# First loads as five slices of one array, value weights' split and last maxima of the first half placed earlier

## The diff under test

The small constants, x, the four context chunks and the three weights become one array in DRAM and one tile `front`, laid out in the order: constants and x | chunk 0, wk | wq, chunk 1 | wv, chunk 2 | chunk 3. Five loads take these five slices (before: eight loads). The second load's row is 4 KB a partition, the third's and fourth's 5.5 KB; the rows of wk, wq, wv and chunk 0 were 2 KB. A wait for wk or chunk 0 is now a wait for both, and likewise for the others. The remaining constants stay in one load after them. DVE makes the low part of wv before the low part of K(0, 1) and K(1, 1), not between them. PE takes M(0, 3) before V(10), not after it, and DVE reduces it before it makes the low part of K(1, 3); the waits of MB and S for that low part are moved to the second half. The dummy matmuls go from 16 to 12 and from 3 to 2.

```diff
+C_CTX[0] = C_X + D
+C_WK = C_CTX[0] + DC * EDGES[1]
+C_WQ = C_WK + DC * D
+C_CTX[1] = C_WQ + DC * D
+C_WV = C_CTX[1] + DC * (EDGES[2] - EDGES[1])
+C_CTX[2] = C_WV + DC * D
+C_CTX[3] = C_CTX[2] + DC * (EDGES[3] - EDGES[2])
+C_FRONT = C_CTX[3] + DC * (T - EDGES[3])
+FRONT = (0, C_CTX[0], C_WQ, C_WV, C_CTX[3], C_FRONT)
...
-    order += M(0, 1) + V(3, 4) + K(2) + M(1, 1) + V(5, 6, 7, 8) + M(0, 2) + K(3) + V(9, 10) + M(0, 3)
-    order += V(11, 12) + [("MB", 0)]
+    order += M(0, 1) + V(3, 4) + K(2) + M(1, 1) + V(5, 6, 7, 8) + M(0, 2) + K(3) + V(9) + M(0, 3)
+    order += V(10, 11, 12) + [("MB", 0)]
...
+        ctx_loaded = [keys_loaded, queries_loaded, values_loaded, last_loaded]
...
-            sp.dma_start(const[:, 0:C_FIRST], io["table"][:, 0:C_FIRST]).then_inc(first_loaded, 16)
-            load_context(0)
-            sp.dma_start(wk[:].rearrange("p c n -> p (c n)"), io["wk"]).then_inc(wk_loaded, 16)
-            sp.dma_start(wq[:].rearrange("p c n -> p (c n)"), io["wq"]).then_inc(wq_loaded, 16)
-            load_context(1)
-            sp.dma_start(wv[:].rearrange("p c n -> p (c n)"), io["wv"]).then_inc(wv_loaded, 16)
-            load_context(2)
-            load_context(3)
-            sp.dma_start(const[:, C_FIRST:C_END], io["table"][:, C_FIRST:C_END]).then_inc(const_loaded, 16)
+            for i, loaded in enumerate(front_loaded):
+                at = slice(FRONT[i], FRONT[i + 1])
+                sp.dma_start(front[:, at], io["front"][:, at]).then_inc(loaded, 16)
+            sp.dma_start(const[:], io["table"]).then_inc(const_loaded, 16)
...
-            keep_clock(16, what=warm)
+            keep_clock(12, what=warm)
...
                 if c == 0:
                     pe.wait_ge(identr_ready, 1)
-                    pe.wait_ge(klo_ready, DC * NCH)
+                pe.wait_ge(klo_ready, DC * NCH - 1 + c)
...
+                if p == 0:
+                    pe.wait_ge(klo_ready, DC * NCH - 1 + c)
                 if s == 0:
-                    pe.wait_ge(klo_ready, DC * NCH)
...
-                    keep_clock(3, what=warm)
+                    keep_clock(2, what=warm)
...
                 if item[0] == "K":
-                    keep_k_lo(*item[1:])
+                    if item != ("K", 1, NCH - 1):
+                        keep_k_lo(*item[1:])
                     if item == ("K", 1, 0):
                         split_lo(1)
-                    elif item == ("K", 0, 1):
                         dve.wait_ge(vhi_ready, 1)
-                        dve.tensor_tensor(w_lo[:, :, D:2 * D], wv[:], w_hi[:, :, D:2 * D].bitcast(F32),
+                        dve.tensor_tensor(w_lo[:, :, D:2 * D], wv, w_hi[:, :, D:2 * D].bitcast(F32),
                                           ALU.subtract).then_inc(vlo_ready, 1)
...
                 elif item[0] == "M":
                     for f in range(2):
                         keep_max(*item[1:], f)
+                    if item == ("M", 0, NCH - 1):
+                        keep_k_lo(1, NCH - 1)
```

More of the change, by code:

```diff
@@ L52 @@
 C_X = C_BK + DC
-C_FIRST = C_X + D
-C_ROPE = C_FIRST
+C_CTX = [0] * NCH
+C_CTX[0] = C_X + D
[7 more added lines that the diff above has]
+FRONT = (0, C_CTX[0], C_WQ, C_WV, C_CTX[3], C_FRONT)
+C_ROPE = 0
 C_RANK = C_ROPE + 4 * DH
@@ L72, in rope_table, with first_constants @@
     return np.stack([np.stack([cos, cos], -1), np.stack([-sin, sin], -1)], 1).reshape(NQ, 2 * DH)
+def first_constants():
+    c = np.zeros((P, C_BQ), np.float32)
+    c[:, C_IDENT:C_HEAD] = np.eye(P)
+    c[:, C_HEAD:C_EPS] = np.arange(P)[:, None] // DH == np.arange(HC)[None, :]
+    c[:, C_EPS:C_BQ] = [LN_EPS, RMS_EPS * LN_EPS, RMS_EPS]
+    return c
 def shape_constants():
-    row = np.arange(P)
     two = lambda a: np.concatenate([a, a], 0)
     c = np.zeros((P, C_SHAPE), np.float32)
-    c[:, C_IDENT:C_HEAD] = np.eye(P)
-    c[:, C_HEAD:C_EPS] = row[:, None] // DH == np.arange(HC)[None, :]
     c[:, C_ROPE:C_RANK] = two(np.concatenate([rope_table(1e6), rope_table(1e4)], 1))
@@ L84, in shape_constants @@
     c[:, C_MASK:C_FOLD] = two(np.where(np.arange(NQ)[None, :] >= np.arange(NQ)[:, None], 0.0, NEG))
-    c[:, C_EPS:C_BQ] = [LN_EPS, RMS_EPS * LN_EPS, RMS_EPS]
     c[:, C_FOLD:C_SHAPE] = two(np.eye(NQ))
@@ L139, in perceiver @@
         const = sb("const", [P, C_END])
-        ident = const[:, C_IDENT:C_HEAD]
-        x_in, bo_row = const[:, C_X:C_FIRST], const[:, C_BO:C_END]
+        front = sb("front", [P, C_FRONT])
+        ident = front[:, C_IDENT:C_HEAD]
+        x_in, bo_row = front[:, C_X:C_X + D], const[:, C_BO:C_END]
         x_bo = sb("x_bo", [P, D])
@@ L145, in perceiver @@
         xn_t = sb("xn_t", [P, DC, NQ])
-        wq = sb("wq", [P, DC, D])
-        wk, wv = (sb(n, [P, DC, D]) for n in ("wk", "wv"))
+        wq, wk, wv = (front[:, at:at + DC * D].rearrange("p (c n) -> p c n", c=DC) for at in (C_WQ, C_WK, C_WV))
         w_hi, w_lo = (sb(n, [P, DC, 2 * D], F32R) for n in ("w_hi", "w_lo"))
         wo_pad = sb("wo_pad", [P, 4, DM])
-        bq_col, bk_col, bv_col = const[:, C_BQ:C_BK], const[:, C_BK:C_X], const[:, C_BV:C_NORM]
-        raw = sb("raw", [P, DC * T])
+        bq_col, bk_col, bv_col = front[:, C_BQ:C_BK], front[:, C_BK:C_X], const[:, C_BV:C_NORM]
         ctx_hi, ctx_lo = (sb(n, [P, DC, TP], F32R) for n in ("ctx_hi", "ctx_lo"))
@@ L183, in perceiver @@
         x1 = sb("x1", [P, D])
-        free, taken = raw, [0]
+        free, taken = front[:, C_CTX[1]:C_FRONT], [0]
         def over_raw(r, n):
@@ L215, in perceiver @@
         xt_ps, q_ps = bank[4], bank[5]
-        first_loaded, const_loaded, wq_loaded, wk_loaded, wv_loaded = (
-            sem(n) for n in ("first_loaded", "const_loaded", "wq_loaded", "wk_loaded", "wv_loaded"))
-        ctx_loaded = [sem(f"ctx_loaded{n}") for n in range(NCH)]
+        first_loaded, keys_loaded, queries_loaded, values_loaded, last_loaded = front_loaded = [
+            sem(n) for n in ("first_loaded", "keys_loaded", "queries_loaded", "values_loaded", "last_loaded")]
+        ctx_loaded = [keys_loaded, queries_loaded, values_loaded, last_loaded]
+        const_loaded = sem("const_loaded")
         wo_loaded = sem("wo_loaded")
@@ L266, in raw_part @@
         def raw_part(n):
-            at = slice(DC * EDGES[n], DC * EDGES[n] + DC * width(n, real=True))
-            return at, raw[:, at].rearrange("p (c t) -> p c t", c=DC)
+            return front[:, C_CTX[n]:C_CTX[n] + DC * width(n, real=True)].rearrange("p (c t) -> p c t", c=DC)
         def max_banks(c, n, f):
@@ L279, in _ @@
         def _(sp):
-            def load_context(n):
-                at = raw_part(n)[0]
-                sp.dma_start(raw[:, at], io["ctx_t"][:, at]).then_inc(ctx_loaded[n], 16)
-            sp.dma_start(const[:, 0:C_FIRST], io["table"][:, 0:C_FIRST]).then_inc(first_loaded, 16)
-            load_context(0)
-            sp.dma_start(wk[:].rearrange("p c n -> p (c n)"), io["wk"]).then_inc(wk_loaded, 16)
-            sp.dma_start(wq[:].rearrange("p c n -> p (c n)"), io["wq"]).then_inc(wq_loaded, 16)
-            load_context(1)
-            sp.dma_start(wv[:].rearrange("p c n -> p (c n)"), io["wv"]).then_inc(wv_loaded, 16)
-            load_context(2)
-            load_context(3)
-            sp.dma_start(const[:, C_FIRST:C_END], io["table"][:, C_FIRST:C_END]).then_inc(const_loaded, 16)
+            for i, loaded in enumerate(front_loaded):
+                at = slice(FRONT[i], FRONT[i + 1])
+                sp.dma_start(front[:, at], io["front"][:, at]).then_inc(loaded, 16)
+            sp.dma_start(const[:], io["table"]).then_inc(const_loaded, 16)
             sp.dma_start(wo_pad[:, :, 0:D], io["wo"].rearrange("p (j n) -> p j n", j=4)).then_inc(wo_loaded, 16)
@@ L315, in split_lo @@
                 pool.wait_ge(hi_ready, n + 1)
-                pool.tensor_tensor(ctx_lo[:, e, c], raw_part(n)[1][:, e], ctx_hi[:, e, c].bitcast(F32),
+                pool.tensor_tensor(ctx_lo[:, e, c], raw_part(n)[:, e], ctx_hi[:, e, c].bitcast(F32),
                                    ALU.subtract).then_inc((lo0_ready, lo1_ready)[e], 1)
@@ L322, in spread_queries @@
                 pool.tensor_tensor(dst[:, c], src[:, c, :].bitcast(F32).unsqueeze(1).to_broadcast([P, HC, NQ]),
-                                   const[:, C_HEAD:C_EPS].unsqueeze(2).to_broadcast([P, HC, NQ]),
+                                   front[:, C_HEAD:C_EPS].unsqueeze(2).to_broadcast([P, HC, NQ]),
                                    ALU.mult).then_inc(qbd_ready, 1)
@@ L421, in project_q @@
                 pe.wait_ge(xt_ready, 1)
-                pe.wait_ge(wq_loaded, 16)
+                pe.wait_ge(queries_loaded, 16)
                 for c in range(DC):
@@ L711, in inv_sqrt @@
                 act.activation(out, log, ACT.Exp, scale=-0.5).then_inc(ready, 1)
-            eps = lambda i, r: const[0:r, C_EPS + i:C_EPS + i + 1]
+            eps = lambda i, r: front[0:r, C_EPS + i:C_EPS + i + 1]
             def split_hi(n):
@@ L717, in split_hi @@
                 act.wait_ge(ctx_loaded[n], 16)
```

(33 more changed lines are left out.)

## The program it belongs to

```python
x = x + _L0_xattn_ref(_layernorm(x, axis=-1), ctx_1024, ctx_1024, Wq, bq, Wk, bk, Wv, bv, Wo, bo)
# inside, D_MODEL = 256, NUM_HEADS = 16, D_K = 16:
qh = _split_heads(q @ Wq + bq)
kh = _split_heads(k @ Wk + bk)
vh = _split_heads(v @ Wv + bv)
scores = jnp.einsum('bhsd,bhtd->bhst', qh, kh) / np.sqrt(D_K)
attn = jax.nn.softmax(scores, axis=-1)
out = jnp.einsum('bhst,bhtd->bhsd', attn, vh)
return out.transpose(0, 2, 1, 3).reshape(B, S, D_MODEL) @ Wo + bo
```

## The kernel as it stood

| what | before |
|---|---|
| time, median of 3 runs | 95.37 us |
| the profiled execution's own time | 95.33 us |
| its span in the profile (slowest core, 6) | 93.5 us |
| spans of the 8 cores | 92.6 to 93.5 us |
| busy, share of span: PE, DVE, ACT, POOL | 91%, 45%, 45%, 39% |
| PE in the chain that ended last | 67% |
| granted clock, all slices | 9 or more tenths |
| GB/s in the first eight slices of 2.34 us | 33, 192, 224, 320, 261, 262, 291, 371 |
| DMA packets under 2 KB, under 8 KB, all | 1760, 2912, 3051 |

### Its profile

One profiled execution on the slowest core, in us unless ns is written; L12 is line 12 of the kernel. 1 busy time (PEld: TensorE's weight loads), 2 busy tenths in 40 slices (PEclk: granted clock), 3 DMA queues, 4 the chain that ended last, 5 costly groups with the idle time before them and its releaser, 6 DMA issues.

```text
span 93.5 us, 2465 instructions; the slowest of 8 cores (92.6 to 93.5 us)
## 1 busy us (share of the span) xinstructions
PE 85.0 (91%) x1044; PEld 57.8 (62%) x1044; DVE 42.1 (45%) x100; ACT 41.9 (45%) x93; POOL 36.7 (39%) x57
## 2 busy tenths in 40 slices
PE   5997787999999969899999999999989999999970
PEld 2334655879789859777778888753535363535420
DVE  0216457883679592044493080064522343225910
ACT  5220747704452664967537566603731272124020
POOL 3130095899700008998999980000400240012000
PEclk9999999999999999999999999999999999999999
DMA  1989999999700000000000000000000000000001
GB/s 33 192 224 320 261 262 291 371 372 308 266 28 0 0 0 0 7 0 7 0 7 4 7 4 7 0 0 7 0 0 0 0 4 0 7 0 0 0 0 28
DMA packets 3051, 7.05 MB, mean 75 GB/s; under 512 B 280, under 2 KB 1760, under 8 KB 2912
## 3 DMA queue, kind: packets, MB, share of 16 engines
q1 hardware_dynamic: 3040, 6.90, 24.9%
HBM read 6.83 MB, written 0.07 MB: 74 GB/s over the span
## 4 chain that ended last, share of the span: by engine, by line
PE 67%; DVE 13%; DMA 6%; ACT 5%; issue 2%; POOL 1%; SPq 1%; DVEq 0%
PE banks L508 11%; PE banks L459 9%; PE banks L533 7%; PE banks L445 7%; DMA wk<-wk_dram 6%; PE banks L473 5%; PE banks L407 4%; PE banks L684 4%; DVE maxima L898 3%; PE banks L518 3%; PE banks L667 2%; PE banks L656 2%; PE banks L620 2%; PE banks L485 1%; POOL ctx_lo L316 1%
## 5 line engine op out<-in xcount | busy, mean ns | idle before, releaser
L898 DVE TENSOR_REDUCE maxima<-banks 128x2 f32<-128x896 f32 (+2 forms) x16 | 15.3, 988 | 8.0 <-PE banks L473 8.0
L780 ACT ACTIVATE probs<-banks 128x1024 f32<-128x1024 f32 (+1 forms) x14 | 13.5, 963 | 7.6 <-PE banks L518 7.6
L407 PE MATMUL banks<-ident_b 128*128 128x512 bf16 x38 | 11.1, 382 | 0.0
L316 POOL TENSOR_TENSOR ctx_lo<-raw,ctx_hi 128x448 fp32r<-128x448 f32 (+2 forms) x6 | 6.0, 1020 | 8.9 <-ACT ctx_hi L718 8.9
L733 ACT ACTIVATE k_hi<-banks,const 128x448 fp32r<-128x448 f32 (+2 forms) x8 | 4.8, 596 | 9.7 <-PE banks L445 9.7
L533 PE MATMUL banks<-probs,v 128*17 128x64 f32 (+1 forms) x416 | 8.3, 220 | 0.3 <-ACT probs L780 0.3
L459 PE MATMUL banks<-w_hi,ctx_hi 128*128 128x256 f32 (+1 forms) x26 | 7.8, 300 | 0.6 <-DVE w_lo L920 0.6
L885 DVE SCALAR_TENSOR_TENSOR k_lo<-banks,const,k_hi 128x448 fp32r<-128x448 f32 (+2 forms) x8 | 5.1, 636 | 6.0 <-ACT k_hi L733 6.0
L533 PEld LDWEIGHTS banks<-probs,v 128*17 128x17 f32 (+1 forms) x416 | 6.1, 97 | 2.3 <-issue 1.3
L407 PE MATMUL banks<-warm 128*128 128x512 bf16 x19 | 6.6, 514 | 1.0 <-DVE warm L861 1.0
L459 PE MATMUL banks<-w_lo,ctx_hi 128*128 128x256 f32 (+1 forms) x26 | 7.3, 282 | 0.0
(11 more groups left out here) (174 smaller groups left out, 163.1 us busy)
## 6 DMA issues: line engine op xcount, KB each, us to landing
ew<-expert_w_dram SPq DMA_DIRECT2D x1, 2048.0 KB, 15.1
raw<-ctx_t_dram SPq DMA_DIRECT2D x2, 448.0 KB, 8.1
wo_pad<-wo_dram SPq DMA_DIRECT2D x1, 512.0 KB, 11.8
raw<-ctx_t_dram SPq DMA_DIRECT2D x1, 449.0 KB, 10.5
lqkv<-l_wqkv_dram SPq DMA_DIRECT2D x1, 384.0 KB, 10.9
raw<-ctx_t_dram SPq DMA_DIRECT2D x1, 256.0 KB, 4.3
wk<-wk_dram SPq DMA_DIRECT2D x1, 256.0 KB, 5.9
wq<-wq_dram SPq DMA_DIRECT2D x1, 256.0 KB, 6.3
```

What stands on the lines that cost most here:

```text
L316: pool.tensor_tensor(ctx_lo[:, e, c], raw_part(n)[1][:, e], ctx_hi[:, e, c].bitcast(F32), ALU.subtract).then_inc((lo0_ready, lo1_ready)[e], 1)
L407: pe.matmul(idle, what[:], what[:].unsqueeze(1).to_broadcast([P, 4, P]), start=True, stop=True)
L780: act.activation(probs[s % PR][0:r, :, 0:n].rearrange("p h t i q -> p h t (i q)"), s_bank[0:r, s % SC * 2:s % SC * 2 + 2, 0:n * HALF * NQ] ...
L898: dve.tensor_reduce(maxima[:, c, 2 * f:2 * f + 2, n], max_banks(c, n, f)[:, :, 0:width(n, real=True)], AX.X, ALU.max).then_inc(m_taken, 1)
```

## Timing with the edit

Run time went up by 1.9%.

The changed kernel took 97.11 us (median of 4 runs, 96.70 to 97.93); the kernel before took 95.38 us beside it. The ratio is 1.0193, with a 95% interval of 1.0127 to 1.0259: slower by 1.2 to 2.7%, about 1.8 us. The profiled execution took 97.08 us, its slowest core (2) has a span of 95.3 us.

What follows compares the result with a forecast made beforehand. PE's chain was taken to set the end, held up by wk's load, wv's low part and the last maxima: 0.8 + 0.6 + 0.65 = 2.05 us, so 95.37 - 2.05 = 93.3 us, range 92.6 to 94.3 us.

Steps and rivals of the forecast that it cites:

- First loads: Before PE's first keys: chunk 0 and wk in one issue with longer rows land earlier, net gain 0.8 us.
- I estimate that both land 1.0 us earlier.: Chunk 0 and wk, joined in one load issued about 0.45 us sooner with rows twice as long, land 1.0 us earlier.
- The query weights come with chunk 1 and may be late by some tenths.: Before the query matmuls: wq, loaded together with chunk 1, may arrive some tenths of a us late.
- Value weights, a gain of 0.6 us.: Before the value matmuls: DVE makes wv's low part earlier, removing PE's 0.59 us wait; gain 0.6 us.
- Maxima, a gain of 0.65 us.: Last row maxima: M(0, 3) before V(10) starts DVE's reductions 0.7 us sooner, PE's 0.78 us wait nearly vanishes; gain 0.65 us.
- PE held up in three places.: PE's chain sets the end and is held up by wk's load, wv's low part and the last maxima.
- The strongest way to the other side.: Rival: PE waits 2.5 us for joined loads (wq behind chunk 1, wv behind chunk 2), ending at 95.8 us; slower 0.04.

## Looking back

### Why the prediction was wrong

The prediction was 93.3 us (92.6 to 94.3), a gain of 2.05 us with a chance of 0.94; the kernel became 1.8 us slower.

**The main cause.** PE makes the first keys, then the queries. The query weights (wq) were put into one load of 704 KB with context chunk 1, which nothing needs before the query results are out. On the slowest core PE began the queries at 10.60 us instead of 9.35, and behind this everything moved. With the dummy matmuls of before put back into the changed kernel it was at 1.0050 of before, and with that one load split in two besides at 0.9918: 1.26 us. About as much came by the clock, which the removed dummy matmuls let fall. On the slowest core PE idled 1.15 us before the keys, and its granted clock fell to half, 1.2 GHz, for 6.8 us, which cost 1.58 us. This happened on four of eight cores, and for 3.4 us on a fifth; on two of the five the gap was not before the keys but before the queries (1.94 and 1.31 us), for the late load. Putting the removed dummies back moved the ratio from 1.0193 to 1.0050, 1.36 us. The two moves of order gave 0.9 us. From before: -0.9 us for order, +1.35 for the joined loads at the old dummies (from 0.9908 with the moves alone to 1.0050), +1.36 for the missing dummies, 1.8 us together. The two losses cannot be parted more sharply than this: by the medians of all executions they are 1.7 and 0.9 us, and the clock was cut on some cores with the old dummies too.

The profiled executions show the same sum core by core. From the start of the queries to the end of the span every core at full clock takes 83.0 to 83.3 us with the new order, whatever the loads; so what is left is when the queries start, and the clock.

| kernel | latest start of the queries | from there to the end, cores at full clock | cores with half clock |
|---|---|---|---|
| before | 9.35 us | 84.2 to 84.3 us | none |
| moves of order alone | 9.23 us | 83.2 to 83.3 us | none |
| the changed kernel | 10.60 us | 83.1 to 83.2 us | 84.7 to 84.9 us (6.8 us of it), 83.9 us (3.4 us) |
| dummies of before put back | 10.55 us | 83.1 to 83.2 us | 83.4 to 83.5 us (3.4 us) |
| and four more before the queries | 10.82 us | 83.0 to 83.2 us | none |
| dummies of before, wq's load apart | 9.52 us | 83.0 to 83.1 us | none |
| dummies of before, eight loads | 9.29 us | 83.0 to 83.2 us | none |

Point by point:

- *First loads, a gain of 0.8 us.* This is the step that failed, in each of its parts: with the dummies that were dropped beside them, the new loads cost 2.7 us (from 0.9908 to 1.0193).
  - *"I estimate that both land 1.0 us earlier."* Not on the slowest core. The first instruction that used chunk 0 or wk began between 5.10 and 7.70 us over the cores; before, the split of wk began at 6.50 to 7.49 us. Some cores win over a microsecond, and the slowest lose, and the slowest core is the metric. Where the latest landing was earlier, it gave nothing either: with wq's load apart and the old dummies the joined load was used at 5.04 to 6.99 us, but on the slowest core PE was in its dummies until 8.11 us, 0.5 us after both splits were done, and the time was 0.9918 of before against 0.9908 with the order alone. The Trainium skill (DMA: Bandwidth & Descriptors, section "Why a DMA increments its semaphore by 16 and not by 1") says that a DMA runs on up to 16 engines that finish independently, and that only the full count means all data landed. No trace here shows the engines singly; the spread between cores would fit.
  - *"The query weights come with chunk 1 and may be late by some tenths."* The queries began 1.25 us later on the slowest core, 0.33 us of it since the keys began later. The sum had no own term for it. The rows allowed one: wq landed 6.3 us after its issue, the context loads of 448 KB 8.1 us after theirs, and PE's timeline had no idle time before the queries, so no slack to put it in.
  - The clock was in neither sum nor rival, though the change took five dummies away and a late load makes the kind of gap that they fill. The Trainium skill (TensorE: Matmul & The Clock Gate, Part 1) says that activity releases a throttled PE clock and idleness returns it to half; the runs agree (1.00 and 0.50 are the levels seen, and in the changed kernel the five cores that fell had stood idle for 1.0 us or more before the keys or the queries). Fewer dummies alone did nothing to the kernel before (95.20 us, ratio 1.0008), and four more before the queries held every core at 0.99 or more in all ten runs, but at 95.76 us. So the loss by the clock came from dummies and joined loads together, and what is left of the loss with the clock held is the late load.
- *Value weights, a gain of 0.6 us.* Right in the mechanism: PE's wait of 0.59 us for their low part is gone, and the weights arrived in time. From ACT's split of chunk 1 to the first value matmul it is 0.66 us less (5.33 us before, 4.67 with the moves of order alone).
- *Maxima, a gain of 0.65 us.* The wait of 0.78 us for the last row maxima is gone, but two waits for DVE's first reductions of the maxima came in its place, 0.42 us. Values started sooner, DVE did not. From the first value matmul to the spreading of the maxima 0.42 us remained. The two moves together measured 0.9 us where 1.25 had been summed.
- *PE held up in three places.* There was a fourth: PE waits 0.69 us for ACT's high split of chunk 1 before, and 0.70 us on a full-clock core of the changed kernel. Nothing in the change touched it.
- *The strongest way to the other side.* The joined loads making PE wait was named as the rival, at 95.8 us, with a chance of 0.04. This mechanism was one of the two that won. That it measured 95.76 us with the clock held up is in part luck: the rival let the value weights come late too and took back a gain of 0.8 us that was never there. The rest, up to 97.11, is the clock.

What stays open: why the clock fell on some cores and not on others with gaps of similar size. In the changed kernel a core with 0.98 us before the queries kept it and one with 1.31 us did not, while in the kernel before with fewer dummies a core with 1.12 us before the keys kept it. Why some loads land later on one core than on another is open too.

### What to carry to other kernels

Joining loads saves issues, but what shares a semaphore arrives with its last byte. Before joining, look for the idle time that the consumer of the earlier part has in front of it: where PE waits for nothing before that use, there is no slack. The array can be one all the same: in eight slices with a semaphore each it took 94.24 us, the lowest here, though not clear of the moves of order alone (94.42). Count the dummies that bridge a load against its latest landing on any core, and look for gaps behind every wait for a load, not only the first. Dummies hold the clock, but they do not make a late load come: four more before the queries ended the clock cuts and took the kernel only from 1.0050 to 1.0044 of before (0.4 us by the medians).

### What the runs showed of the hardware

- Longer rows did not bring the first loads in sooner on the slowest core: with rows of 4 and 5.5 KB its first four slices moved 33, 177, 253 and 259 GB/s, with rows mostly of 2 KB the slowest core of before moved 33, 192, 224 and 320. One array in eight slices, in the order of before, did not load worse than separate arrays: ratios 0.9877 and 0.9908, with intervals that overlap.
- A half clock granted for 6.8 us cost 1.58 us, not half of that stretch, since the stretch is in part set by other engines: a core at full clock stood 0.70 us in it for ACT's split of chunk 1, and a core at half clock did not. Half clocks of 3.4 us cost 0.8 us on one core of the changed kernel and 0.3 to 0.4 us with the dummies of before.
- With the same program, cores of one chip differed by 2.6 us in when the second load was first used (5.10 to 7.70 us) and by 1.7 us in when the queries began (8.91 to 10.60 us). The spans, 92.0 to 95.3 us, follow the start of the queries and the clock, not the second load: a core that used it at 5.46 us had a span of 95.0 us, as it waited 1.94 us for the third and lost its clock.
